# Attention on eight cores: the spare-bank jobs placed behind a batch's high products

### What does this kernel compute?

```python
h = einsum('bse,end->bsnd', x, proj_weight)          # x: layer norm of (4, 4096, 1024); 16 heads of 64
q = einsum('bsnd,ndh->bsnh', h, attn_weight)
scores = einsum('bsnh,brnh->bsnr', q, h) / head_dim
w = softmax(scores, axis=-1)
v = einsum('brnd,ndh->brnh', h, value_weight)
attn_out = einsum('bsnr,brnh->bsnh', w, v)
x = x + attn_out.reshape(b, s, -1) @ out_w.T + out_b
# then a layer norm and a gated feed-forward with quantised rows and ternary weights (1024 -> 4096 -> 1024)
```

### What does the change do?

The call of the job moves from the loop into `batch(t)`. It is the same call with the same arguments. The order on TensorE becomes: second scores of the next batch, high products, the job, first scores of the batch after that, low products, sums. The programs of the other engines are as before.

```diff
@@ -783,6 +783,8 @@
             for i, it in enumerate(its):
                 value(it, whi[i], 0, first=True)
                 value(it, whi[i], 1)
+            if t + 1 in JOB_AT:
+                job(*JOB_AT[t + 1], t=t + 1)
             scores(t + 2, 0)
             te.wait_ge(v_wl, 2 * t + 2)
             for i, it in enumerate(its):
@@ -802,8 +804,6 @@
         scores(1, 0)
         for t in range(NBT):
             scores(t + 1, 1)
-            if t + 1 in JOB_AT:
-                job(*JOB_AT[t + 1], t=t + 1)
             batch(t)
```

### What does the profiler show before the change?

How to read it: one execution, slowest core, us unless ns; L and a number is a source line. 1 busy time by engine, 2 the same in 40 slices (tenths; PEclk the granted TensorE clock), 3 DMA queues, 4 the chain that set the end, 5 groups by cost and what they waited for, 6 DMA issues and landing times.

```text
span 2656.7 us, 75825 instructions; the slowest of 8 cores (2646.2 to 2656.7 us)
## 1 busy us (share of the span) xinstructions
PE 2555.5 (96%) x30982; PEld 1407.7 (53%) x30998; DVE 2011.9 (76%) x2300; ACT 1771.3 (67%) x1526; POOL 263.5 (10%) x385
## 2 busy tenths in 40 slices
PE   4998989999999999999999999999999999999998
PEld 2444445655656656556556566565444444444444
DVE  5776669999999999999999999897645545554553
ACT  5665569999999999999989999985323223222221
POOL 1233411010010010010100100001000000000000
PEclk9999999999999999999999999999999999999999
DMA  8887623332232322322323322215210011001000
GB/s 225 253 268 252 184 73 117 109 102 75 97 94 70 109 70 70 113 62 70 121 81 102 91 57 66 78 54 167 88 40 32 24 33 40 24 25 48 17 9 25
DMA packets 91524, 241.59 MB, mean 91 GB/s; under 512 B 40624, under 2 KB 40752, under 8 KB 80944
## 3 DMA queue, kind: packets, MB, share of 16 engines
q1 hardware_dynamic: 72256, 182.71, 22.7%
q0 software_dynamic: 18928, 54.02, 6.2%
HBM read 181.76 MB, written 42.07 MB: 84 GB/s over the span
## 4 chain that ended last, share of the span: by engine, by line
PE 82%; ACT 4%; issue 4%; DVE 4%; DVEq 3%; DMA 1%; POOLq 0%; POOL 0%; ACTq 0%; SPq 0%
PE av L765 22%; PE ps L697 15%; PE pf_g L876 8%; PE pf_u L884 8%; PE pf_d L857 8%; PE psm L796 8%; PE ph L725 5%; PE pf_d L823 4%; ACT w L974 2%; DVE wlo L1347 1%; DVEq L1266 1%; PE ps L649 1%; PE pf_t L843 1%; DVEq L1136 1%; ACT lhi L937 1%
## 5 line engine op out<-in xcount | busy, mean ns | idle before, releaser
L1347 DVE SCALAR_TENSOR_TENSOR wlo<-w 128x1536 bf16<-128x1536 bf16 (+1 forms) x768 | 1184.4, 1582 | 103.1 <-ACT w L974 63.8
L974 ACT ACTIVATE w<-ps,cb,esc 128x1536 f32<-128x1536 f32 (+1 forms) x768 | 1107.2, 1492 | 119.2 <-PE ps L697 116.0
L697 PE MATMUL ps<-qq,hb 128*32 128x512 f16 x8192 | 612.8, 379 | 11.1 <-DVEq L1266 4.9
L765 PE MATMUL av<-w,vv 128*32 128x512 bf16 x8192 | 547.8, 390 | 2.9 <-DVE at L1368 1.2
L697 PEld LDWEIGHTS ps<-qq,hb 128*32 128x32 f16 x8192 | 291.9, 95 | 197.0 <-issue 68.1
L765 PEld LDWEIGHTS av<-w,vv 128*32 128x32 f16 x8192 | 267.2, 95 | 183.4 <-issue 30.7
L796 PE MATMUL psm<-w,onesb 128*32 128x512 bf16 x2048 | 310.9, 397 | 0.0
L765 PE MATMUL av<-wlo,vv 128*32 128x512 bf16 x4096 | 300.2, 379 | 8.8 <-DVE wlo L1347 8.8
L796 PE MATMUL psm<-wlo,onesb 128*32 128x512 bf16 x2048 | 288.8, 380 | 0.0
L1101 ACT ACTIVATE f_sg<-pf_g,f_sc 128x512 f32<-128x512 f32 x128 | 87.9, 687 | 258.6 <-PE pf_g L876 253.8
L876 PE MATMUL pf_g<-f_wg,f_xT 128*128 128x512 fp8e4 x1024 | 242.8, 380 | 1.4 <-ACT f_xT L1082 1.4
(11 more groups left out here) (193 smaller groups left out, 2342.7 us busy)
## 6 DMA issues: line engine op xcount, KB each, us to landing
raw<-wgT SPq DMA_DIRECT2D x32, 1024.0 KB, 6.5
raw<-wuT SPq DMA_DIRECT2D x32, 1024.0 KB, 6.6
raw<-wdT SPq DMA_DIRECT2D x32, 1024.0 KB, 5.5
xa<-x_full SPq DMA_DIRECT2D x32, 512.0 KB, 9.5
h_d<-hst POOLq DMA_DIRECT2D x96, 128.0 KB, 6.4
hb<-h_d SPq DMA_DIRECT2D x6, 2048.0 KB, 10.1
raw<-owT SPq DMA_DIRECT2D x8, 1024.0 KB, 9.4
rbc<-rc_d SPq DMA_DIRECT2D x64, 128.0 KB, 3.7
```

The costliest lines, as they stand in the source:

```text
L697: mm = te.matmul(score(hx, m)[32 * g:32 * g + 32, i * 512:(i + 1) * 512], hb[:, p % 2, hx, rc * 128 + 32 * g:rc * 128 + 32 * g + 32], qq[p ...
L765: mm = te.matmul(av[32 * g:32 * g + 32, :], v[:, g // 2, rc, o:o + 32], w[g // 2], start=(first and rc == 0), stop=(last and rc == 31), ti ...
L974: ac.activation(w32[:, t % 3, hx, 0:512 * m], score(hx, m), AFT.Exp, bias=cb[:, p % 2, 2 * sc + hx:2 * sc + hx + 1], scale=esc[:, 0:1]).th ...
L1347: v.scalar_tensor_tensor(wlo[:, t % 3, hx, 0:512 * m], w16[:, t % 3, hx, 1:1024 * m:2], -65.0 / 64, w32[:, t % 3, hx, 0:512 * m], ALU.mult ...
```

### How long did it take before?

| | before |
|---|---|
| measured, median of 3 runs | 2674.23 us (2658.66 to 2676.09) |
| profiled execution, its own time | 2658.28 us |
| profiled span, slowest core | 2656.7 us (cores 2646.2 to 2656.7) |
| TensorE busy | 2555.5 us (96%) |
| VectorE busy | 2011.9 us (76%) |
| ScalarE busy | 1771.3 us (67%) |
| GpSimd busy | 263.5 us (10%) |
| weights' low halves on VectorE (L1347) | 1184.4 us, 768 instructions |
| exponentials on ScalarE (L974) | 1107.2 us, 768 instructions |
| products with the values, high and low (L765) | 547.8 and 300.2 us |

### What happened to the run time?

The edit cost 1.0% of the run time.

The kernel got slower by 1.0%: its time is 1.0100 of the kernel before, with a 95% interval of 1.0059 to 1.0142, which at 2674 us is about 27 us.

What follows compares the result with a forecast made beforehand. TensorE, busy 198.34 of 200 us, was taken as the bound; no instruction is added or removed, and only about 3 us of cost was expected. The median should stay in the earlier band: 2672 us, range 2656 to 2688.

Steps and rivals of the forecast that it cites:

- The step that failed: Query and weight jobs on TensorE: ScalarE reads them after later exponentials, so their later place would cost nothing.
- get the next scores when it did before: In each affected step job (0.55 us) and high products (1.48 us) swap; the sum to the next scores stays about 2.03 us.
- VectorE's copies of value blocks: VectorE's copies of the 56 value jobs, behind late transposes: 0.6 us late in one step, up to 0.9 us in others.
- The route named as the strongest to a slower kernel: VectorE, 92% busy, fails to catch up; each of 56 copies passes 0.75 us to TensorE, 42 us in all, for 2716 us.
- the 14 ahead of a new group of queries: Value jobs where VectorE must also free the value bank: some 0.2 us each, about 3 us, the only expected cost.
- their extra 0.12 us: High products on TensorE take 1.48 us behind a job against 1.36; the difference should only move to the scores.

### Why was the prediction wrong?

**The main cause.** A job is a small piece of TensorE's work whose result goes into a spare bank of PSUM: a query or weight job is copied out by ScalarE first, a value job by VectorE alone. The kernel lost about 27 us because ScalarE came to the spare bank before the late query and weight jobs were done. With the 28 query jobs alone moved, the attention was 14.8 us longer; with the 16 weight jobs alone, 13.2 us; with both and the rest, 28.5 us. On core 0 of the changed kernel ScalarE waited 13.7 us for the 28 query jobs (0.5 each) and 14.1 us for the 16 weight jobs (0.9 each), where it had waited for none, and that core's attention was 25.5 us longer. In the mean of 8 cores, the three batches from each such job on grew by 13.6 us in sum for all 28 query jobs and by 12.2 us for 15 of the 16 weight jobs.

**The step that failed.** The forecast said that query and weight jobs "are read by ScalarE after later exponentials, so their place on TensorE is not felt". The order is right, and the conclusion was not worked out in microseconds: the term was put at nothing. ScalarE goes through two exponentials of a batch of two chunks, 1.21 us each, waits 0.57 us for scores between them, and then wants the bank. In the kernel before, counted from the end of the exponential that frees the bank (medians of core 4), a query job was done at 2.07 us and a weight job at 2.43, and ScalarE began its copies at 3.01 and 2.96. That is a slack of 0.94 and 0.53 us. High products of 1.36 us don't fit into either. In the changed kernel the jobs ended at 3.24 and 3.87 us and the copies began at 3.40 and 3.97. The forecast rests on no row of ScalarE around such a job; its rows belong to value jobs only.

**That it is a deadline** and not the new place is shown by two kernels between the two orders. With all jobs behind the first chunk's high products, 0.45 us later than before, ScalarE waited for none and the attention grew by 1.5 us. Behind the second chunk's, 0.9 us later, the query jobs were just in time (2.7 us for all 28) and the weight jobs weren't (ScalarE idle 0.38 us ahead of one; 6.8 us for 15 of them). A cost in proportion to the move would have been 9.5 and 19 us in the attention; 1.5 and 10.4 us were measured. The ratios alone, 1.0014 (0.9985 to 1.0043) and 1.0052 (1.0025 to 1.0078), would not have told the two apart.

**Why TensorE feels it.** The forecast had ScalarE get the next scores when it did before, and so it does: they are in their banks in time. But ScalarE takes them only when its copy and its side work are done. Behind a late weight job, copy, side work, exponential and the scores that wait for its banks followed each other without slack, and TensorE stood idle for 0.78 us. From 450 to 1900 us TensorE's waits for an exponential rose from 2.7 to 17.3 us on core 4. Over the attention, in the mean of 8 cores, all of TensorE's idle time rose from 21.9 to 45.5 us, and 15.8 us of that rise are waits for an exponential. The other 4.9 of the 28.5 us are no idle time and were not taken apart; scores that had waited did take longer, 0.83 us for 12 matmuls where others took 0.65. By the Trainium skill, page "PSUM — Partial Sum Buffer", section "Engine vs sequencer instructions", the queues of ScalarE and VectorE are strict first-in, first-out; the trace agrees, as no later exponential ran ahead of a copy that was waiting 0.82 us.

**A smaller share.** TensorE's wait for a job's completion, at the scores that want the spare bank back, rose by 3.8 us in the mean of 8 cores. This share belongs to the query jobs: on core 0 the wait was 4.8 us over 14 times before, 8.0 over 28 with the query jobs alone moved, 5.0 over 13 with the weight jobs alone, and 7.9 over 28 in the changed kernel. VectorE did not come much later to them: it began its part 4.17 us after the freeing exponential before and 4.21 after (medians of core 4). Why TensorE then waits for every one of them was not tried and stays open.

**What was right.** VectorE's copies of value blocks did come late by what was forecast: 0.59 us of idle time in one step where 0.6 was named. The route named as the strongest to a slower kernel, VectorE handing on 42 us, did not occur: with the value jobs alone moved the time was 1.0009 of before (0.9971 to 1.0047). It was right, then, that the 56 value jobs cost little.

**What only looks right.** The forecast put their cost at 3 us, at 0.2 us for each of the 14 ahead of a new group of queries, where VectorE also frees the value bank. With the value jobs alone moved the attention was 3.7 us longer, but the three batches from those 14 jobs on grew by 0.1 us in sum, and TensorE's wait for that bank was 1.0 us on core 0, where it had been 0.8. The agreement of 3 and 3.7 us is luck, and 3.7 us is within what the cores of that execution differ by (1477.7 to 1486.0 us).

**The high products behind a job.** That their extra 0.12 us would only move to the scores was right: in the changed kernel high products took 1.36 to 1.39 us and the scores behind a job 0.76, where scores had 0.65. The Trainium skill, page "TensorEngine Tiling (Array Packing)", section "Key Properties", says that a change of tiling mode drains TensorE; with as many changes of width in either order, the rows agree with a cost of about 0.1 us that goes where the change goes.

**The range.** Its upper end, 2688 us, was built on the spread of the times before, and its middle, 2672 us, lies below their 2674 us although the forecast's own sum gave 3 us more. The kernel took 2691.79 and 2705.18 us. With the missing 13.6 and 12.2 us on top of its 3 us, the sum would have given some 29 us and a time of about 2703 us.

### What carries over to other kernels?

When work on the busiest engine is reordered, the sum on that engine says little; for each result that moves, find the engine that reads it, the time at which that engine arrives, and the slack between the two, kind by kind. A reader that stood in the loop which feeds the busiest engine (here ScalarE, with exponentials queued behind the copy) handed on nearly all of its wait; one that would have waited anyway (here VectorE) only exchanged one wait for another. Where something has to move later, move it by less than the smallest slack: behind one chunk instead of three it was nearly free.

### What was not expected of the hardware?

VectorE was busy for 184 of 200 us (92%) in the middle of the attention and still took in 31.7 us of new waits for transposes at a cost of about 2 us (between 8 us less and 13 us more by the interval). The waits were exchanged, not added: on core 0 its waits for exponentials fell from 64.5 to 32.1 us when the value jobs alone moved, while those for transposes rose from 0 to 30.9. ScalarE, busy for 93% in the same stretch, took in next to nothing when all jobs moved: on core 0 its new waits for jobs, 13.7 and 14.1 us, went with an attention 25.5 us longer, and its waits for scores only fell from 116.2 to 112.4 us. The busy share doesn't tell the two apart; what each would otherwise have waited for does.

In the changed kernel TensorE also stood still once for 2.15 us within a batch's high products, at 1747 us, with no engine or transfer that the profile names, and ScalarE's longest wait for a job, 3.38 us, contains it. What caused it stays open.
